# Cross-attention: the transposes of the attention weights issued at the end of the preceding iteration

**Profile.** One profiled execution on the slowest core, in us unless ns is written; L12 is line 12 of the kernel. 1 busy time (PEld: TensorE's weight loads), 2 busy tenths in 40 slices (PEclk: granted clock), 3 DMA queues, 4 the chain that ended last, 5 costly groups with the idle time before them and its releaser, 6 DMA issues. The chain is left out here.

```text
span 1056.1 us, 15811 instructions
## 1 busy us (share of the span) xinstructions
PE 1006.7 (95%) x5804; PEld 842.0 (80%) x5805; DVE 621.4 (59%) x1068; ACT 388.7 (37%) x731; POOL 332.9 (32%) x257
## 2 busy tenths in 40 slices
PE   9899999998899999999999999789999999999997
PEld 8888888887478878787887877678888888888886
DVE  3747777788845533655638367762556727457261
ACT  3346666676323201211202012331534515534241
POOL 0248585864100000000000000281266534356262
PEclk9789999999999999999999999699999999999999
DMA  9503333349642131111100003771357444757200
GB/s 339 153 2 101 105 117 100 102 131 260 209 159 80 40 97 52 41 50 40 51 33 8 1 11 130 259 242 70 118 190 255 164 164 140 244 189 250 71 24 27
DMA packets 76455, 127.28 MB, mean 121 GB/s; under 512 B 12679, under 2 KB 25703, under 8 KB 75376
## 3 DMA queue, kind: packets, MB, share of 16 engines
q1 hardware_dynamic: 70480, 111.85, 32.2%
q0 software_dynamic: 4880, 12.59, 3.7%
q10 hardware_dynamic: 1040, 2.10, 0.6%
HBM read 112.03 MB, written 17.89 MB: 123 GB/s over the span
## 5 line engine op out<-in xcount | busy, mean ns | idle before, releaser
L66 PE MATMUL f_up<-f_w_hi,f_xT_lo 128*128 128x512 f32 x320 | 128.9, 403 | 1.4 <-DVE f_xT_lo L61 1.4
L68 PE MATMUL f_up<-f_w_hi,f_xT_hi 128*128 128x512 f32 x320 | 125.7, 393 | 0.0
L67 PE MATMUL f_up<-f_w_lo,f_xT_hi 128*128 128x512 f32 x320 | 125.3, 391 | 0.0
L1354 DVE TENSOR_TENSOR f_w_lo<-f_raw,f_w_hi 128x1024 fp32r<-128x1024 f32 (+1 forms) x59 | 106.5, 1835 | 3.1 <-issue 1.9
L1354 POOL TENSOR_TENSOR f_w_lo<-f_raw,f_w_hi 128x2048 fp32r<-128x2048 f32 x18 | 98.3, 5484 | 29.9 <-ACT f_w_hi L1450 29.9
L1450 ACT CAST f_w_hi<-f_raw 128x2048 fp32r<-128x2048 f32 x48 | 91.8, 1915 | 37.4 <-PE f_up L68 18.3
L1063 POOL COPY s_v<-s_v_all 128x1024 f32<-128x1024 f32 x4 | 4.2, 1044 | 300.3 <-PE s_ring L68 300.3
L633 ACT ACTIVATE x_attn<-x_score,x_negmax 128x257 f32<-128x257 f32 x128 | 59.1, 475 | 47.3 <-DVE x_negmax L661 47.3
L66 PEld LDWEIGHTS f_up<-f_w_hi,f_xT_lo 128*128 128x128 f32 x320 | 60.6, 189 | 13.0 <-DVE f_xT_lo L61 1.6
L68 PEld LDWEIGHTS f_up<-f_w_hi,f_xT_hi 128*128 128x128 f32 x320 | 60.4, 189 | 13.0
L67 PEld LDWEIGHTS f_up<-f_w_lo,f_xT_hi 128*128 128x128 f32 x320 | 60.7, 190 | 11.5
(11 more groups left out here) (309 smaller groups left out, 2502.1 us busy)
## 6 DMA issues: line engine op xcount, KB each, us to landing
f_raw<-in_w SPq DMA_DIRECT2D x32, 1024.0 KB, 5.2
f_raw<-in_ffn_wo SPq DMA_DIRECT2D x16, 1024.0 KB, 7.4
ctx_out<-ctx_tile SPq DMA_DIRECT2D x32, 256.0 KB, 3.7
o_raw<-ctx_out SPq DMA_DIRECT2D x8, 1024.0 KB, 4.9
x_more_end<-last_key_weights SPq DMA_DIRECT2D x22, 256.0 KB, 3.4
p_wq<-in_Wq SPq DMA_DIRECT2D x4, 1024.0 KB, 10.1
x_raw<-in_ctx SPq DMA_DIRECT2D x32, 128.0 KB, 3.4
o_wo<-in_Wo SPq DMA_DIRECT2D x16, 256.0 KB, 5.6
```

What stands on the lines that cost most here:

```text
L66: nc.tensor.matmul(out, lhs_lo, rhs_hi, start=first, stop=False)
L67: nc.tensor.matmul(out, lhs_hi, rhs_lo, start=False, stop=False)
L68: return nc.tensor.matmul(out, lhs_hi, rhs_hi, start=False, stop=last)
L1354: return engine.tensor_tensor(w_lo[:, p, at], raw[:, p, at], w_hi[:, p, at].bitcast(F32), ALU.subtract)
```

**Starting point.**

| what | value |
|---|---|
| time, median of three runs | 1059.2 us (1057.52 to 1060.23) |
| time of the profiled execution | 1057.91 us |
| span of the profiled execution | 1056.1 us |
| mean granted TensorE clock | 0.982 |
| TensorE busy | 1006.7 us, 95% of the span |
| VectorE busy | 621.4 us, 59% |
| ScalarE busy | 388.7 us, 37% |
| GpSimd busy | 332.9 us, 32% |

**Reference program.**

```python
q_hk = (hidden_q @ Wq.T).reshape(b, s, H, K)
q_big = jnp.einsum('bshk,hkq->bshq', q_hk, w_kc_q)
kv_rope = kv_c * cos[None] + _rotate_half(kv_c) * sin[None]
q_r = jnp.einsum('bshq,hqr->bhsr', q_big, W_qr)
k_r = jnp.einsum('bld,hdr->bhlr', kv_rope, W_kr)
scores = jnp.einsum('bhsr,bhlr->bhsl', q_r, k_r)
attn = jax.nn.softmax(scores, axis=-1)
ctx_c = jnp.einsum('bhsl,bld->bhsd', attn, kv_rope)
```

**Modification.** The two `aT` entries of batch n-3 stood at the head of iteration n. They now stand at the tail of iteration n-1. Inside a group the order of the entries that have work for an engine is the same as it was, since the next iteration's head follows directly. Between two groups it is not: the `aT` entries now stand ahead of the `queries` and `qr` entries there, and the new group's first scores follow the last `queries` directly. The list's tail is rewritten so that each remaining `aT` still precedes its `av`. The banks of the ring are dealt out in the new order.

```diff
             for b in range(GB):
                 n = GB * i + b
-                if n >= LAG:
-                    steps += probs(*divmod(n - LAG, GB))
                 steps += [("sc", i, b)]
                 if more and b < SLOTS:
                     steps += [("qr", i + 1, b)]
...
                 steps += [("rc", i, b)]
+                if n >= LAG - 1:
+                    steps += probs(*divmod(n - LAG + 1, GB))
             if more:
                 steps += queries(i + 1, 0) + [("qr", i + 1, PAIRS - 2)] + queries(i + 1, 1) + [("qr", i + 1, PAIRS - 1)]
                 steps += queries(i + 1, 2) + queries(i + 1, 3)
         for b in range(GB - LAG, GB):
-            steps += probs(SG - 1, b) + [("av", SG - 1, b)]
+            steps += [("av", SG - 1, b)] + (probs(SG - 1, b + 1) if b + 1 < GB else [])
```

**After the run.** New time over old: 1.003, so close to no change.

The changed kernel takes 1061.26 us, the median of 20 runs (1058.62 to 1064.88), against 1058.43 us for the kernel before, timed beside it in 20 runs (1054.83 to 1061.37). The ratio is 1.003, with a 95% interval of 1.0021 to 1.004. So it is slower, by 2.8 us (2.2 to 4.2 us by the interval).

The account below looks back on a forecast made before the run. TensorE was taken to bound the kernel where the change acts. Three places, each losing 0.9 us and regaining 0.2 us, made 3 x (0.9 - 0.2) = 2.1 us slower: 1061.3 us, range 1059.0 to 1063.3.

Parts of the forecast that it names:

- the credit: Between groups: part of the 2.2 us that transposes wait for the weighted sums' store goes, 0.2 us for each place.
- Where the change acts: Only the three stretches between groups change, as every engine keeps its order inside a group; no instruction added or removed.
- The main cause: Before the scores: cover is lost, so their last quarter waits for VectorE's remainders of the last query banks, 0.9 us.
- The wait in front: Ahead of the queries: the moved transposes start when VectorE frees the weighted sum's bank, at 214.00, 1.3 us later than before.
- The scores' start: Behind the queries: 7.4 us to the transposes, with their 0.5 us wait, shrink by it; scores begin at about 221.2, as before.
- The size of the last quarter's wait: At the scores' last quarter: remainders move by 1.3 us to about 223.2 against 222.34, so 0.9 us of wait.
- The other side: Between groups: ScalarE and VectorE keep up, TensorE saves the transposes' 0.5 us, giving 1058.2 us; faster by over 0.3%: 8%.

**Why the prediction was right.**

The prediction was 1061.3 us, 2.1 us slower than before, within 1059.0 to 1063.3. Measured were 1061.26 us and 2.8 us slower. The direction and the main mechanism held; some terms were mis-sized, and one, the credit, named a wait that did not change. A stretch is here TensorE's time from the weighted sums ahead of the queries to the first transpose behind the next weighted sums, once between each two groups.

- **Where the change acts.** It said that only the three stretches between groups change. They lost 1.24 to 1.28 us each, and the rest of the loop lost nothing.
- **The main cause.** It said that the scores lose the cover of the transposes, the TensorE work in whose time VectorE finished the last queries, and that their last quarter then waits for VectorE's remainders. This is the largest part of the slowdown. With those remainders and ScalarE's copies cut to an eighth, a stretch of the changed kernel fell from 14.19 to 13.10 us, by 1.09 us where 1.25 had been lost; the same cut shortened a stretch of the kernel before by 0.56 us, the wait of its transposes. With other TensorE work (a `qr`, a part of the next group's queries) put between queries and scores in both orders, the changed order cost 0.34 us a stretch and not 1.28.
- **The wait in front.** It said that the queries would begin 1.3 us later, since they now wait for the transposes and for the bank of the weighted sum. They began 1.43 us later (2.99 us after the weighted sums' start, not 1.56), with a wait of 0.50 us.
- **The scores' start.** It said that the scores would start at about 221.2, as before, as the time lost in front is regained behind. Its own terms, 214.00 + 7.4 - 0.5, give 220.9. They started 0.15 us later than before (223.57 - 213.40 against 221.18 - 211.16): from the first queries on it took 7.18 us, not 6.9. With the remainders cut in both orders, a loss of 0.72 us a stretch stays: about 0.6 us for the wait in front and 0.1 us for a small wait of the next `qr` for the transposes' remainders, which the prediction did not have. So the loss in front is regained in part, by the 0.56 us that the transposes no longer wait.
- **The size of the last quarter's wait.** This term was too small: 0.9 us of delay was forecast, and 1.15 came (225.73 - 213.40 against 222.34 - 211.16). The remainders ended 1.53 us later and not 1.3 (225.67 - 213.40 against 221.90 - 211.16), and the quarter started 0.06 us after them. Its first matmul then took 0.39 us and not 0.28, which makes 1.25 us in all.
- **The credit.** It gave 0.2 us a place back, by less waiting of the transposes for the weighted sums' store, just there. That step failed. The wait named stayed (2.2 and 2.1 us), and none of its six times in the kernel before lies in a stretch: they are at 106.4, 136.2, 157.3, 187.2, 208.0 and 233.8 us. An amount of that size, 0.28 and 0.18 us, came back between the stretches by another wait, the one for `x_qr_lo` (1.0 to 0.3 us), but with the order of before and a `qr` ahead of the scores, or the last remainders cut, these parts were as short (36.24 to 36.27 us, against 36.57 and 36.44 in the kernel before).
- **The other side.** A faster kernel was to come if ScalarE and VectorE kept up with the queries and the scores waited no longer than the 0.5 us saved. The scores' waits cost 1.09 us, against 0.56 us saved.

The absolute time agrees to 0.1 us by chance, as two errors cancel: the forecast added 2.1 us to 1059.2 us, and beside the changed kernel the one before took 1058.43 us and the rise was 2.8 us.

**What to carry to other kernels.**

A small block of independent TensorE work between a producer and its consumer is not idle filling: ahead of moving it, read when the other engines finish the producer's last result and count what stays in between. Here 1.0 us of transposes hid work that ended 0.44 us ahead of its use. Where all blocks share a short ring of banks, moving a block also moves a wait for its bank: TensorE waited 0.50 us with the transposes in front of the queries and 0.53 us with them in the middle.

**What the runs showed of the hardware.**

- A stretch repeats far better than a whole run. The first and second stretch of each kernel agree within 0.04 us. The third stretch, which putting a `qr` ahead of the scores leaves alone, was 14.16 us against 14.19 and 12.93 against 12.94 with and without it, in separate traces. Whole runs of the kernel before spread over 6.5 us, and the loop's first weighted sum started between 86.2 and 90.5 us in the traces. A difference of 1 us in a stretch is read from two rows; with 11 or 12 runs of a kernel the interval of its whole time was 2.3 to 3.6 us wide.
- A wait can cost more than the matmul's row says. The wait in front is 0.50 us on the matmul's row and 0.7 us on the weight load's (2.1 us in three). With the remainders cut it cost about 0.6 us: the queries began 1.45 us later, behind transposes of 0.86 us.
